# Loads of the ternary weights in the second out projection, and the wait ahead of the feed-forward's first products

**Trace summary.** The page is one execution under the profiler, slowest core; times in us unless marked ns, Lnnn a source line. Parts: engine busy times, 40 slices in busy tenths (PEclk is TensorE's granted clock), DMA queues, the critical chain, the costliest instruction groups (busy, mean ns, idle before and its releaser), DMA issues.

```text
span 2619.2 us, 41641 instructions; the slowest of 8 cores (2605.8 to 2619.2 us)
## 1 busy us (share of the span) xinstructions
PE 2290.1 (87%) x13826; PEld 1015.5 (39%) x13826; DVE 1681.1 (64%) x2997; ACT 910.9 (35%) x1027; POOL 570.8 (22%) x509
## 2 busy tenths in 40 slices
PE   5687788787787778788899999999999999999997
PEld 2233333333333333343344444444444444444443
DVE  4667877537768877746556565655656565665654
ACT  1167888742257877762111111111111111111110
POOL 3444545223445554422000000000000000000000
PEclk9798999668998988859899999999999999999999
DMA  8756566677556766779422222231222222221221
GB/s 177 155 128 165 165 166 176 190 185 236 154 133 177 197 176 170 221 204 314 146 46 68 53 57 56 54 69 41 69 53 60 53 57 65 45 69 45 69 45 41
DMA packets 389817, 311.03 MB, mean 119 GB/s; under 512 B 315368, under 2 KB 335848, under 8 KB 388072
## 3 DMA queue, kind: packets, MB, share of 16 engines
q1 hardware_dynamic: 384424, 289.49, 42.8%
q0 software_dynamic: 3456, 6.29, 1.6%
q10 hardware_dynamic: 1728, 12.58, 1.5%
HBM read 192.94 MB, written 46.14 MB: 91 GB/s over the span
## 4 chain that ended last, share of the span: by engine, by line
PE 46%; DVE 23%; issue 10%; POOL 8%; DMA 5%; ACT 5%; SPq 2%; DVEq 1%; POOLq 0%; ACTq 0%
PE pS L867 22%; PE pU L867 20%; POOL statq L1017 6%; ACT pball L459 3%; DVE tf L696 3%; PE pT L867 3%; DMA s_x<-outst 2%; DVE zb L553 2%; DVE statq L546 2%; DVE yb L734 2%; DVE mvx L674 1%; DVE msum L574 1%; SPq L292 1%; DVE qkeven L564 1%; DVE bn L512 1%
## 5 line engine op out<-in xcount | busy, mean ns | idle before, releaser
L867 PE MATMUL pS<-w,xqT 128*128 128x512 fp8e4 x4096 | 897.7, 380 | 26.3 <-DVE tf L696 13.4
L459 ACT ACTIVATE pball<-pS,cols 128x1024 bf16<-128x1024 f32 (+1 forms) x576 | 594.6, 1066 | 104.0 <-PE pU L867 99.6
L867 PEld LDWEIGHTS pS<-w,xqT 128*128 128x128 bf16 x4096 | 399.4, 98 | 519.7 <-issue 46.2
L487 ACT ACTIVATE slb<-pS,cols 128x512 f32<-128x512 f32 x256 | 175.9, 687 | 1138.9 <-PE pS L867 1138.8
L696 DVE SCALAR_TENSOR_TENSOR tf<-pS,cols,slb 128x512 f32<-128x512 f32 x256 | 191.9, 750 | 433.1 <-ACT slb L487 420.5
L867 PE MATMUL pU<-w,tqT 128*128 128x512 fp8e4 x2048 | 448.7, 380 | 7.5 <-DMA tqT<-tqb 7.5
L867 PE MATMUL pU<-vall,pball 128*128 128x65 bf16 x4352 | 267.7, 208 | 64.7 <-POOL pball L1070 45.6
L1017 POOL TENSOR_TENSOR mv<-mv,nhalf 128x1 f32<-128x1 f32 x64 | 57.2, 893 | 1165.7 <-DVE mv L730 1058.4
L1017 POOL TENSOR_TENSOR statq<-statq,nhalf 128x8 f32<-128x8 f32 x128 | 245.9, 1921 | 254.1 <-DVE statq L548 244.7
L867 PEld LDWEIGHTS pU<-w,tqT 128*128 128x128 bf16 x2048 | 200.7, 98 | 250.5 <-issue 9.9
L867 PEld LDWEIGHTS pU<-vall,pball 128*128 128x128 bf16 x4352 | 192.9, 105 | 226.7 <-issue 219.1
(11 more groups left out here) (107 smaller groups left out, 1709.1 us busy)
## 6 DMA issues: line engine op xcount, KB each, us to landing
wst<-wg SPq DMA_DIRECT2D x64, 512.0 KB, 4.7
wst<-wu SPq DMA_DIRECT2D x64, 512.0 KB, 4.5
wst<-wd SPq DMA_DIRECT2D x64, 512.0 KB, 4.6
xin<-x_in SPq DMA_DIRECT2D x32, 512.0 KB, 4.6
pw<-wqk SPq DMA_DIRECT2D x32, 512.0 KB, 4.8
xres<-x_in SPq DMA_DIRECT2D x32, 512.0 KB, 8.3
s_x<-outst SPq DMA_DIRECT2D x32, 512.0 KB, 7.2
x1b<-s_x SPq DMA_DIRECT2D x32, 512.0 KB, 4.0
```

What stands on the lines that cost most here:

```text
L459: a.activation(used(pbuf(N)), used(scb(N)[:]), AF.Exp, bias=mbias, scale=1.0 / 64).then_inc(exp_a, 1)
L487: a.activation(slb[:, (n % 2) * 512:(n % 2 + 1) * 512], gub(n)[:, 0:512], AF.Silu, scale=sgate(t)).then_inc(si_a, 1)
L867: return t.matmul(out_ap, lhsT, rhs, start=start, stop=stop, tile_position=tp, skip_group_check=True)
```

**Old kernel.**

- median of 3 runs: 2623.1 us (2621.79 to 2624.2)
- the profiled execution: 2620.78 us, span of its slowest core 2619.2 us
- spans of the eight cores: 2605.8 to 2619.2 us
- second out projection, core 5 (first to last tile's write by ScalarE): 1182.80 to 1251.53 us
- busy in the whole span: PE 87%, DVE 64%, ACT 35%, POOL 22%

**Reference program.**

```python
x = x + layernorm(attention(layernorm(x)))        # x: (16, 2048, 1024) f32, 16 heads of 64
x = x + layernorm(ffn(layernorm(x)))

def attention(x):
    q, k = split(x @ W_qk);  v = x @ W_v          # q and k are normalized per head
    A = exp(q @ k.T) * tril
    return (A / A.sum(-1)) @ v @ W_out

def ffn(x):                                       # inner size 4096
    gate = silu(bitlinear(x, w_gate));  up = bitlinear(x, w_up)
    return bitlinear(gate * up, w_down)

def bitlinear(x, w):                              # weights rounded to -1, 0, 1
    return act_quant(x) @ weight_quant(w).T       # activations rounded to -128..127
```

**Modification.** Two things. In the second sequence's out projection `load_w8` is issued after tiles 0, 4, 8 and 12 (loads 0 to 3) instead of after tiles 0, 2, ..., 12 (loads 0 to 6), and the remaining eight loads, 4 to 11, instead of five, 7 to 11, are issued after tile 15. TensorE waited ahead of the feed-forward for ScalarE to have written all 32 out projection tiles; now step 0 waits for tile 12 of the second sequence (which frees pS), step 1 for tile 13 (pS2), and the first down product for all of them.

```diff
@@ act_program
                 if s == SEQ - 1 and tt == 0:
                     for i in range(3):
                         a.wait_ge(d_pst[i], 16 * 32)
-                if s == SEQ - 1 and tt % 2 == 0 and tt < 14:
-                    load_w8(tt // 2)
-        for i in range(7, 12):
+                if s == SEQ - 1 and tt % 4 == 0:
+                    load_w8(tt // 4)
+        for i in range(4, 12):
             load_w8(i)
@@ pe_program
-        t.wait_ge(on_a, 2 * NT)
         for T in range(TT_ALL + 1):
             if T < TT_ALL:
                 t.wait_ge(d_xt, 16 * (T + 1))
                 for n in range(8):
                     if T == 0:
                         t.wait_ge(d_w8[n], 16)
+                        if n < 2:
+
+                            t.wait_ge(on_a, 2 * NT - 3 + n)
                     if 8 * T + n >= 2:
                         t.wait_ge(tt_v, 8 * T + n - 1)
@@
                 t.wait_ge(d_tt, 64 * T)
                 if T >= 2:
                     t.wait_ge(df_v, T - 1)
+                else:
+                    t.wait_ge(on_a, 2 * NT)
                 for k in range(32):
```

**Outcome.** About level: a run takes 0.25% less time than it did.

| | before | after |
|---|---|---|
| median of 20 runs, all | 2624.28 us | 2620.86 us |
| median of the 15 and 12 undisturbed runs | 2623.2 us | 2614.9 us |
| ratio of undisturbed runs, after to before | | 0.9975, 95% interval 0.9965 to 0.9985 |
| in us, worked out as (1 - ratio) x 2624 | | 6.6 less (3.9 to 9.2) |
| the profiled execution | 2620.78 us | 2629.87 us |

What follows compares the result with a forecast made beforehand. The prediction took the DMA engines to bound the kernel from tile 3 of the second out projection to the first feed-forward row tile; 8.5 plus 1.6 us, summed as 10, gave 2613 us, range 2608 to 2619.

Steps and rivals of the forecast that it cites:

- The loads' term: In tiles 3 to 15 of the second out projection, fewer weight loads win back 8.5 of at most 11.1 us.
- The wait's term: At the feed-forward's start, steps 0 and 1 run in TensorE's 12.8 us gap and step 2 starts earlier, winning 1.6 us.
- The loads moved behind tile 15 come in time: Three loads moved behind tile 15 take 3 us each; steps needing them start over 14 us after issue.
- The feared way to the other side: Behind tile 15, eight issues back up near 3 us each, steps 4 to 7 wait, near 2627 us; chance of slower 0.04.

**Why the prediction was right, and which term of it missed.**

The forecast was 10 us of gain, of which 8.5 in the out projection and 1.6 from the looser wait; measured were 6.6 (3.9 to 9.2), and 7.5 by the stretches of the profiles. The loads' term held, in mechanism and size. The wait's term came out with the wrong sign, and the total stayed near the forecast only because that term is small beside the other.

- **Main cause.** The second out projection was bound by the DMA because seven weight loads of 1 MB ran beside its stores: on core 5 ScalarE's writes waited 33.0 us for stores before, 5.5 us after. With one load per four tiles instead of two, its 16 tiles take 59.1 us instead of 68.1, median of the eight cores. With the loads alone moved, the kernel took 0.9968 of the time before; with the wait alone loosened, 0.9995 (0.9985 to 1.0004). The gain comes from the moved loads.
- **How large.** 8.5 us was forecast from a tile's bytes over the DMA's rate (4.7 us with half a load, 3.9 with a quarter), beside 3.8 us that the engines need. 9.0 came, and most tiles on core 5 follow one another at 3.80 us. With no load at all in the stage the tiles took 58.2 us, so the four left cost only 0.9. The reason is a floor: a tile's write waits for the store of the tile three before it, which leaves the store some 8 us. Stores landed in 9.6 us before (median, core 5), in 6.2 with the change and in 3.4 with no load, and the last step brings next to nothing.
- **The loads moved behind tile 15 come in time.** This held: with eight loads issued there, no step of row tile 0 waited for weights. But the forecast did not see what they delay instead, the transposing DMA of the next row tile's input. With the loads alone moved it landed 5.3 to 9.3 us behind its issue, against 3.0 to 4.9 before, and TensorE waited up to 3.8 us for it. It cost nothing in the end, because TensorE two steps later waits for VectorE's quantization anyhow: at the start of row tile 2 that kernel stood at 81.8 us behind tile 15, before at 82.1.
- **The step that failed: the looser wait wins 1.6 us.** The forecast let the first two feed-forward steps (a step is 16 matmuls) run in TensorE's idle time, and had step 2 start earlier and run at full clock. Step 2 did start about where it was put, 9.2 us behind tile 15's write on core 5 (forecast 8.9, though its terms add to 8.7; 10.5 before). But TensorE had been idle for 12.1 us when it started, and the granted clock was 0.50 of full, the lower level of 1.2 GHz, for the first 5 us of step 2: the SiLU behind it began 6.6 us after the step's start, where a step at full clock takes 3.45. Before, the slow stretch fell on step 0 (5.5 us, granted clock 0.62 from 1253 to 1258), and steps 1 and 2 took 3.5 each. The forecast put the slow stretch at nothing once steps 0 and 1 were early, but it moved to step 2 with the gap. So the third SiLU, which ends step 2, came 14.7 us behind tile 15's write instead of 14.2 (medians of the eight cores): a loss of 0.5 where 1.6 of gain was forecast. The Trainium skill, "TensorE: Matmul & The Clock Gate", Part 1, says that an idle array falls to 1.2 GHz and that there are only two levels. The trace agrees with its 0.50 behind a gap of 12.1 us.
- **Why the loosened wait brought nothing beside the moved loads.** Alone it brought the third SiLU 1.0 us forward (13.2 against 14.2), with five issues of weight loads ahead of the first SiLU, 4.4 us in the median; in the change there are eight, 6.0 us, which uses that up. With the old wait the eight issues were free, since ScalarE waited for step 0 anyhow (the first SiLU at 8.4 us with eight, 8.5 with five). Up to the start of row tile 2 the whole change stands 1.1 us behind its loads alone in the traces (142.6 against 141.5 us). The runs, 0.9975 and 0.9968 with intervals that overlap, do not settle a difference that small, and by the medians of the undisturbed runs the two stand level (8.3 and 8.4 us less than before); whether the looser wait costs anything beside the moved loads stays open.
- **The feared way to the other side**, eight issues that back up on ScalarE's queue at 3 us each, did not come: they took 6.0 us, as forecast. With twelve in a row it begins to show: 12.7 us, over 1 us each.

**What to carry to other kernels.**

Where a stage waits for its stores, count the bytes that share the DMA with them, tile by tile, and move those that nobody needs yet only until the stage runs at its engines' pace: here three loads of seven were worth 9.0 us and the next four 0.9, at a price of 8.7 us behind (at the start of row tile 2, 91.6 against 82.9). A wait that is loosened mostly moves idle time unless everything between the freed work and the next step is freed too; here the gap went from step 0 to step 2, and the slow clock went with it, so that it was paid all the same. Before loads are pushed behind a stage, look at which small DMA on the path will meet them, not only at whether they themselves come in time.

**What the runs showed of the hardware that was not expected.**

The transposing DMA of one tile (`xqT`, 0.26 MB) lands late when weight loads are in flight. It lands in 3.0 to 4.9 us in the kernel before, in 10.0 to 12.5 us with all twelve loads behind tile 15, and in 19.4 to 22.9 us on five cores of the kernel with the loads issued between the SiLUs, in 6.7 to 13.7 us on its other three. Of that kernel's core 3, DMA queues in the 30 us from 1260 on (packets, MB, share of 16 engines; q10 carries the weights, q1 the transposes of `xqT` and `tqT`), and the issues:

```profile
q1 hardware_dynamic: 5280, 1.31, 61.6%
q10 hardware_dynamic: 426, 3.03, 42.7%
...
w<-s_w ACTq DMA_DIRECT2D x1, 1024.0 KB, 19.7
tqT<-tqb SPq DMA_TRANSPOSE x4, 7.2
xqT<-xqb SPq DMA_TRANSPOSE x1, 22.1
```

A weight packet is 7.1 KB (3.03 MB over 426), a transpose's 0.25 KB (1.31 MB over 5280). The last weight load and the transpose ended together, at 1282.8 us (1263.1 + 19.7 and 1260.7 + 22.1). From 1272.2 to 1282.8 us the two queues moved only 86 GB/s together (first two lines). For comparison stand below them the weights' queue of the same core from 1250 to 1260 us, ahead of the transpose, and the transposes' queue of core 5 before, from 1277 to 1281 us, with no weight load beside it:

```profile
q1 hardware_dynamic: 1118, 0.28, 99.0%
q10 hardware_dynamic: 90, 0.63, 22.2%
...
q10 hardware_dynamic: 424, 3.12, 96.9%
...
q1 hardware_dynamic: 1056, 0.26, 33.3%
```

The share times the stretch times 16 engines, over the packets, gives the time of one. As the profile records it, a transpose's packet took 20 ns alone (21 also for the four `tqT` of core 5 before, 4224 packets in 39.7% of 14 us) and 150 ns in these 10.6 us; a weight packet took 366 ns before the transpose was issued and 481 ns in the 30 us. Both kinds were slowed, the small ones far more.

At 1272.2 us, 11.5 us behind the transpose of `xqT`, the four of row tile 0's `tqT` were issued on its queue, and from `xqT`'s issue to its landing 1804 transpose packets went through, where `xqT` alone is 1056. On cores 1 and 5 `xqT` had landed before that point. So the longest landings, 19.4 us and more, have two companions, the weight loads and the transposes of `tqT`. The Trainium skill, "DMA: Bandwidth & Descriptors", section on queues, rings and completion order, says that a DMA engine takes turns between its queues packet by packet, which would have a small packet wait for a large one each time. The direction agrees, but turns alone are not the whole size: packets of both kinds took longer each, and the 30 us moved 145 GB/s in the mean, where the out projection's stretches had 336 to 352 at a full DMA share. Which kind holds up the other, and how much of the 22 us is the weight loads' and how much that of `tqT`, was not isolated.
